# Softmax cross-attention and a quantised feed-forward layer: one order of the score halves, with three pairs of banks, for every tile

### What does this kernel compute?

```python
def reference(x, ctx_1024, ...):            # x: (2, 2048, 512), ctx_1024: (2, 77, 512), float32
    # attention: 16 heads of 32, queries from x, 77 keys and values from ctx_1024
    qh = (layernorm(x) @ Wq.T + bq).reshape(B, Nq, 16, 32).transpose(0, 2, 1, 3)
    kh = (ctx_1024 @ Wk.T + bk) ...
    vh = (ctx_1024 @ Wv.T + bv) ...
    attn = softmax(einsum('bhqd,bhkd->bhqk', qh, kh) * 32 ** -0.5)
    x = x + (einsum('bhqk,bhkd->bhqd', attn, vh) ...) @ Wo.T + bo
    # feed-forward: activations quantised with one scale for the whole tensor, weights with one per row
    xq = act_fake_quant(layernorm(x), clip_x)
    h = act_fake_quant(silu(xq @ wq8(w_gate).T) * (xq @ wq8(w_up).T), clip_down)
    return x + h @ wq8(w_down).T
```

### Which lines change?

In tiles 1 to 6, all four blocks' scores of heads 0 to 7 now come before those of heads 8 to 15, and successive halves use the pairs of banks that begin at 2, 6 and 4 in turn; before, second halves used the pair at 4 and first halves those at 2 and 6. The lists of TensorE, ScalarE and VectorE for the first part are rewritten to that order, and GpSimd follows it through halves(). The fourth transpose of x goes to bank 4 instead of 2 and stands last in TensorE's list. Some waits for exponentials move with the banks. Tile 7 keeps its order, and tile 0 its own with some waits moved.

```diff
--- before.py
+++ after.py
@@ -76,7 +76,7 @@
 BEGUN = 2
 
 
-FIRST_PAIRS = (2, 6, 4)
+PAIRS_IN_TURN = (2, 6, 4)
 
 
 COUNT = dict(
@@ -286,25 +286,20 @@
 
             return isinstance(t, int) and t == TILES - 1
 
-        def by_octets(t):
-
-            return begins(t) or ends(t)
-
         def nth_half(t, k, hf):
 
-            return SUBS * hf + k if by_octets(t) else 2 * k + hf
+            return SUBS * hf + k
 
         def halves(t):
 
-            return [(k, hf) for hf in range(2) for k in range(SUBS)] if by_octets(t) else \
-                [(k, hf) for k in range(SUBS) for hf in range(2)]
+            return [(k, hf) for hf in range(2) for k in range(SUBS)]
 
         def x_bank(t, k):
 
 
             if isinstance(t, int) and t <= 1:
                 return ps[:, 1 if t else k, :]
-            return ps[:, 2 if k == KT - 1 else 0, :]
+            return ps[:, 4 if k == KT - 1 else 0, :]
 
         def q_of(t):
 
@@ -328,9 +323,7 @@
 
             if ends(t):
                 return LAST_PAIRS[nth_half(t, k, hf)]
-            if begins(t):
-                return FIRST_PAIRS[nth_half(t, k, hf) % len(FIRST_PAIRS)]
-            return 4 if hf else 2 + 4 * (k % 2)
+            return PAIRS_IN_TURN[nth_half(t, k, hf) % len(PAIRS_IN_TURN)]
 
         def o_bank(t, k):
 
@@ -713,17 +706,22 @@
                 done(act.activation(oT[:, 0, g, :], ps[:, a_bank(t, g), :], ACT.Copy), "o_lead")
 
             def tile(t, par, first):
-                for k in range(SUBS):
-                    if first:
+                if first:
+                    for k in range(SUBS):
                         x_lead(t + 1, k)
                         exps(t, k, 1)
-                        continue
-                    if k in (0, SUBS - 1):
-                        x_lead(t + 1, k)
-                    exps(t, k, 0)
-                    if 0 < k < SUBS - 1:
-                        x_lead(t + 1, k)
-                    exps(t, k, 1)
+                else:
+                    x_lead(t + 1, 0)
+                    for k in range(SUBS - 1):
+                        exps(t, k, 0)
+                    x_lead(t + 1, 1)
+                    exps(t, 3, 0)
+                    exps(t, 0, 1)
+                    x_lead(t + 1, 2)
+                    exps(t, 1, 1)
+                    exps(t, 2, 1)
+                    x_lead(t + 1, 3)
+                    exps(t, 3, 1)
                 for s in SECOND_HALF:
                     if s[0] == "Q":
                         q_lead(t + 1, s[1])
@@ -1086,29 +1084,54 @@
                 for k in range(SUBS):
                     ln1_stats(2, 0, 2, k)
 
+            def regular_half(t, par, nth2):
+
+                def later_stats(k):
+                    if nth2 is not None:
+                        ln1_stats(t + 2, par, nth2, k)
+
+                neg_max(t, 0, 0)
+                x_trail(t + 1, 0)
+                neg_max(t, 1, 0)
+                x1(t - 1, 1 - par, 0)
+                neg_max(t, 2, 0)
+                later_stats(0)
+                inv_sum(t, 0, 0)
+                x1(t - 1, 1 - par, 1)
+                neg_max(t, 3, 0)
+                inv_sum(t, 1, 0)
+                x_trail(t + 1, 1)
+                neg_max(t, 0, 1)
+                inv_sum(t, 2, 0)
+                later_stats(1)
+                x1(t - 1, 1 - par, 2)
+                neg_max(t, 1, 1)
+                inv_sum(t, 3, 0)
+                x_trail(t + 1, 2)
+                w_max(t, 0, [0])
+                neg_max(t, 2, 1)
+                inv_sum(t, 0, 1)
+                x1(t - 1, 1 - par, 3)
+                neg_max(t, 3, 1)
+                x_trail(t + 1, 3)
+                inv_sum(t, 1, 1)
+                w_max(t, 0, [1])
+                inv_sum(t, 2, 1)
+                later_stats(2)
+                later_stats(3)
+                inv_sum(t, 3, 1)
+                w_max(t, 1, [0, 1])
+                w_inv(t, 0)
+                w_inv(t, 1)
+
             def tile(t, par, nth2, first):
                 if begins(t):
                     first_half()
-                for k in range(0 if begins(t) else SUBS):
-                    neg_max(t, k, 0)
-                    if k:
-                        inv_sum(t, k - 1, 1)
-                    if k == SUBS - 1:
-                        x_trail(t + 1, k)
-                    x1(t - 1, 1 - par, k)
-                    if k >= 2:
-                        w_max(t, 0, [k - 2])
-                    neg_max(t, k, 1)
-                    if k < SUBS - 1:
-                        x_trail(t + 1, k)
-                    if nth2 is not None:
-                        ln1_stats(t + 2, par, nth2, k)
-                    inv_sum(t, k, 0)
-                w_max(t, 1, [0, 1])
-                inv_sum(t, SUBS - 1, 1)
-                if not begins(t):
-                    w_inv(t, 0)
-                w_inv(t, 1)
+                    w_max(t, 1, [0, 1])
+                    inv_sum(t, SUBS - 1, 1)
+                    w_inv(t, 1)
+                else:
+                    regular_half(t, par, nth2)
                 for s in SECOND_HALF:
                     if s[0] == "Q":
                         q_trail(t + 1, s[1])
@@ -1442,7 +1465,7 @@
                 if isinstance(t, int) and t == 0:
                     pass
                 elif k == KT - 1 and not (isinstance(t, int) and t == 1):
-                    after(pe, "exps", t - 1, 2 * (SUBS - 2))
+                    after(pe, "exps", t - 1, 5)
                 elif k:
                     after(pe, "x_trail", t, k - 1)
                 else:
@@ -1476,8 +1499,8 @@
                 if begins(t):
                     pe.wait_ge(sem("k_trail"), KT)
                     after(pe, "q_trail", t, KT - 1 if hf else 1)
-                    if nth_half(t, k, hf) >= len(FIRST_PAIRS):
-                        after(pe, "exps", t, nth_half(t, k, hf) - len(FIRST_PAIRS))
+                    if nth_half(t, k, hf) >= len(PAIRS_IN_TURN):
+                        after(pe, "exps", t, nth_half(t, k, hf) - len(PAIRS_IN_TURN))
                 elif ends(t):
                     n = nth_half(t, k, hf)
                     if n == 0:
@@ -1488,15 +1511,14 @@
                         after(pe, "o_trail", t - 1)
                     elif n >= 3:
                         after(pe, "exps", t, max(m for m in range(n) if LAST_PAIRS[m] == LAST_PAIRS[n]))
-                elif hf and k:
-                    after(pe, "exps", t, 2 * (k - 1) + 1)
-                elif k >= 2:
-                    after(pe, "exps", t, 2 * (k - 2))
-                elif k:
+                elif nth_half(t, k, hf) >= len(PAIRS_IN_TURN):
+                    after(pe, "exps", t, nth_half(t, k, hf) - len(PAIRS_IN_TURN))
+                elif k == 1:
                     after(pe, "o_trail", t - 1)
-                else:
+                elif k == 0:
                     after(pe, "q_trail", t)
-                    after(pe, f"pT_copy{hf}", t - 1)
+                    after(pe, "pT_copy0", t - 1)
+                    after(pe, "pT_copy1", t - 1)
                 for g in (2 * hf, 2 * hf + 1):
                     for s, (a, b) in enumerate(((0, 0), (1, 0), (0, 1))):
                         for r in range(2):
@@ -1520,16 +1542,9 @@
                         after(pe, "exps", t, 3 if n < CHUNKS else 7)
                 elif n >= 4:
                     after(pe, *copy_of(n - 4)[:1], t, copy_of(n - 4)[1])
-                elif begins(t):
-                    after(pe, "exps", t)
-                    if n == 0:
-                        after(pe, "x_trail", t + 1)
-                elif n >= 2:
-                    after(pe, "exps", t)
-                else:
-                    after(pe, "exps", t, 2 * (SUBS - 2))
-                    if n == 0:
-                        after(pe, "x_trail", t + 1)
+                elif n == 0:
+                    after(pe, "exps", t, 6)
+                    after(pe, "x_trail", t + 1)
                 for k in range(SUBS):
                     if c < GH:
                         first = o * 2 * GH * KEYS + c * P
@@ -1548,6 +1563,7 @@
                 elif ends(t):
                     after(pe, "exps", t, 6)
                 else:
+                    after(pe, "exps", t)
                     after(pe, "o_trail", t - 1)
                     if begins(t):
                         landed(pe, "v_moved", V_MOVES)
@@ -1648,18 +1664,24 @@
             def tile(t, par, first):
                 if begins(t):
                     first_half()
-                for k in range(0 if begins(t) else SUBS):
-                    scores(t, par, k, 0)
-
-                    if k in (0, SUBS - 1):
-                        x_T(t + 1, 1 - par, k)
-                    if k == 0:
-                        scores(t, par, k, 1)
-                    o_proj(t - 1, k)
-                    if 0 < k < SUBS - 1:
-                        x_T(t + 1, 1 - par, k)
-                    if k:
-                        scores(t, par, k, 1)
+                else:
```

(17 more changed lines are left out.)

### What did one profiled run look like?

The page is one execution under the profiler, slowest core; times in us unless marked ns, Lnnn a source line. Parts: engine busy times, 40 slices in busy tenths (PEclk is TensorE's granted clock), DMA queues, the critical chain, the costliest instruction groups (busy, mean ns, idle before and its releaser), DMA issues.

```text
span 642.6 us, 11253 instructions
## 1 busy us (share of the span) xinstructions
PE 596.6 (93%) x3608; PEld 366.4 (57%) x3608; DVE 508.7 (79%) x1029; ACT 405.8 (63%) x1111; POOL 248.6 (39%) x294
## 2 busy tenths in 40 slices
PE   6999899989999999899987979999999989999996
PEld 4756577776767777768665544444444434343442
DVE  6979498696896986968857776888988877787986
ACT  2583596777966967778777654646565544599600
POOL 4247869478586695785534910000000000000110
PEclk9999899999999999999999998999999999999999
DMA  8802413533335235133173232111101033279657
GB/s 289 313 2 86 147 53 106 140 132 87 80 132 132 83 104 141 65 89 100 67 224 107 90 100 77 60 65 67 67 0 65 0 132 147 83 289 266 113 99 183
DMA packets 35569, 73.61 MB, mean 115 GB/s; under 512 B 20019, under 2 KB 21043, under 8 KB 30272
## 3 DMA queue, kind: packets, MB, share of 16 engines
q1 hardware_dynamic: 34304, 65.42, 30.7%
q0 software_dynamic: 1216, 7.61, 6.2%
HBM read 45.83 MB, written 22.55 MB: 106 GB/s over the span
## 4 chain that ended last, share of the span: by engine, by line
PE 49%; DVE 20%; ACT 12%; DMA 7%; issue 6%; POOL 5%; DVEq 0%; ACTq 0%; SPq 0%; POOLq 0%
PE ps L1754 20%; ACT pr L684 7%; PE ps L1471 7%; PE ps L1793 6%; PE ps L1539 3%; DVE stats L949 3%; PE ps L1570 3%; DVE nmx L991 3%; DMA out<-x1in 2%; PE ps L1556 2%; PE ps L1560 2%; PE ps L1504 1%; PE ps L1783 1%; DMA wdT<-stage 1%; POOL res L565 1%
## 5 line engine op out<-in xcount | busy, mean ns | idle before, releaser
L1754 PE MATMUL ps<-xqT,wguT 128*128 128x512 bf16 x704 | 156.5, 382 | 1.5 <-DVE hst L1337 0.8
L684 ACT ACTIVATE pr<-ps,nmx 128x77 f32<-128x77 f32 x512 | 135.6, 370 | 18.9 <-DVE nmx L991 18.4
L1754 PEld LDWEIGHTS ps<-xqT,wguT 128*128 128x128 bf16 x704 | 67.8, 98 | 86.8 <-DVE hs L1337 4.0
L843 ACT ACTIVATE sg<-ps,sgu_x 128x512 f32<-128x512 f32 x88 | 60.5, 687 | 79.1 <-PE ps L1754 73.0
L625 POOL DMA_DIRECT2D out<-x1in x7 | 6.8, 976 | 246.9 <-DVE x1in L1383 246.9
L1570 PE MATMUL ps<-wo,oT 128*128 128x512 f32 x384 | 99.5, 405 | 1.9 <-DVE oT L1020 0.7
L1471 PE MATMUL ps<-xT,wq 128*128 128x512 f32 x384 | 96.0, 399 | 2.7 <-DVE qT L981 1.2
L1471 PEld LDWEIGHTS ps<-xT,wq 128*128 128x128 f32 x384 | 69.7, 188 | 23.8 <-issue 5.0
L1570 PEld LDWEIGHTS ps<-wo,oT 128*128 128x128 f32 x384 | 69.6, 189 | 19.6 <-issue 3.2
L1793 PE MATMUL ps<-wdT,wguT 128*128 128x512 bf16 x308 | 67.2, 379 | 2.4 <-DVE wguT L1376 2.4
L559 POOL TENSOR_TENSOR pr<-pr,inv 128x512 f32<-128x512 f32 x64 | 67.4, 1054 | 5.0
(11 more groups left out here) (141 smaller groups left out, 911.4 us busy)
## 6 DMA issues: line engine op xcount, KB each, us to landing
res<-x SPq DMA_DIRECT2D x8, 1024.0 KB, 5.3
out<-res SPq DMA_DIRECT2D x8, 1024.0 KB, 4.2
x1in<-out SPq DMA_DIRECT2D x8, 1024.0 KB, 4.9
xin<-x SPq DMA_DIRECT2D x7, 1024.0 KB, 6.5
out<-x1in POOLq DMA_DIRECT2D x7, 1024.0 KB, 8.1
stage<-w_gu SPq DMA_DIRECT2D x11, 512.0 KB, 3.7
h_dram<-hst SPq DMA_DIRECT2D x22, 256.0 KB, 2.0
hs<-h_dram SPq DMA_DIRECT2D x2, 2816.0 KB, 11.5
```

Of the source, the lines that this page charges most:

```text
L684: m = act.activation(pr[:, k, h * KEYS:(h + 1) * KEYS], src, ACT.Exp, bias=nmx[:, k, at:at + 1], scale=-1.0, **sums)
L843: done(act.activation(sg[:, n % 2, :], ps[:, 2 * GU_BANK[n], :], ACT.Silu, scale=sgu_x[:, it:it + 1]), "silu")
L1754: m = pe.matmul(ps[:, 2 * GU_BANK[n] + part, :], wguT[:, k, part * I + it * P:part * I + (it + 1) * P], xqT[:, par, k, :], start=(k == 0), ...
```

### How long did it take before?

| | |
|---|---|
| time, median of 3 runs | 645.92 us (644.67 to 646.3) |
| the profiled execution: its time; span | 644.24 us; 642.6 us |
| mean granted TensorE clock | 0.994 |
| busy over the span: TensorE, VectorE, ScalarE, GpSimd | 93%, 79%, 63%, 39% |
| stretch 160.63 to 182.68 us (22.05 us): busy TensorE, VectorE, ScalarE, GpSimd | 20.27, 19.64, 19.94, 12.88 us |
| stretch 182.68 to 203.40 us (20.72 us): the same | 20.53, 14.34, 12.52, 17.35 us |

### What was expected?

No single engine was taken to limit tiles 1 to 6: TensorE ran almost gapless in the first part, VectorE set the second part's end. Six tiles at 2.7 us made 16 us more, giving 662 us, range 647 to 671.

### Did it help?

Slower: a run takes 3.5% more time than it did.

| | before | after |
|---|---|---|
| time, median | 646.11 us (4 runs) | 669.05 us (4 runs, 666.7 to 670.24) |
| ratio | | 1.0352, 95% interval 1.0318 to 1.0387 |
| the profiled execution: its time; span | 644.24; 642.6 us | 670.24; 668.6 us |
| mean granted TensorE clock | 0.994 | 0.977 |
| busy: TensorE, VectorE, ScalarE, GpSimd | 596.6, 508.7, 405.8, 248.6 us | 609.8, 514.9, 406.3, 248.9 us |

The change makes the kernel 22.9 us slower. The profiled execution of after is the longest of its four runs, so its trace shows 26.0 us.

What follows compares the result with a forecast made beforehand.

Steps and rivals of the forecast that it cites:

- the step that it put first: Tiles 1 to 6: moving x's fourth transpose to the end of TensorE's list delays the first query remainder 2.4 to 3.2 us.
- The best case that it named: VectorE clears the leftover work in its gaps, second part undelayed, removed TensorE waits count in full: 635.5 us; chance of faster 0.13.
- TensorE's removed waits: First part of tiles 1 to 6: waits of 0.58 and 1.20 us vanish, at most 10.7 us in all, but off the path.
- The early wait: TensorE's second scores wait about 0.6 us for banks 6 and 7, still held by the previous tile's output remainders.
- The fourth transpose of x as what delays: Transpose last on TensorE's list: VectorE's fourth x remainder ends near 179.7 to 180.5 us instead of 178.2, delaying the query remainder.
- The leftover work: VectorE behind the fourth x remainder: three row sums, two statistics, three weight maxima, weight inverses; 6.5 us against 5.6 before.

### Why was the prediction right, and where it missed?

It forecast 662 us, slower, within 647 to 671; the kernel took 669.05 us against 646.11. The direction, the part of the tile and the engine were right. The loss was under-sized, 16 us for 22.9, the step that it put first was not borne out, and the clock was not in the sum. The best case that it named should by its own sum be 645.92 less 10.7, 635.2 us, not 635.5.

**Main cause.** The new order leaves VectorE more work behind the last maximum of a tile: row sums of three blocks, two statistics, three weight maxima and the fourth x remainder pile up there, where it was one row sum, one statistic and two weight maxima; the second halves now end the first part together. From that maximum to the first query remainder VectorE takes 8.91 us instead of 4.46 in a regular tile. From there its list runs on to the last query remainder, which releases TensorE's output projection, and takes 13.3 us for that in tile 3, 13.2 before; so what is late at the first remainder is late at the end. The maximum itself comes 0.6 us sooner (18.87 us for 19.47 after the start of the output remainders that end the tile before), so each such tile is 3.85 us longer before its second part, and the six first parts 22.5 us in the trace. Moving three statistics and the weight maxima to earlier places of VectorE's list, where it had been waiting, with no other engine's list touched, cut the 8.91 to 6.26 us and the kernel's excess over the kernel before from 22.9 to 9.4 us. So 13.5 us of the 22.9 are shown by a run; for the rest there are the parts below, not a full account.

**TensorE's removed waits count for nothing: not tested by themselves.** It said that the 0.58 and 1.20 us which TensorE waited per tile would vanish off the path. They vanished from the trace, and the kernel got slower. But the 1.20 us did lie on the chain of waits of before, which goes from GpSimd's product (181.57) to these transposes (182.68); no run removed the waits and left VectorE's list alone.

**The early wait: right.** It said about 0.6 us for output remainders that hold banks 6 and 7; the trace shows 0.65 us. With the banks in turn alone, in the old order, the kernel took 649.03 us against 643.97, but that kernel had a second wait of 0.77 us of its own, so the 0.65 us by themselves, 3.3 us in tiles 2 to 6, have not been priced. Both waits together made a regular tile's first part 0.7 us longer.

**The fourth transpose of x as what delays: not borne out.** It put this transpose's place at the end of TensorE's list "above all", and derived the later query remainder from it. The times along that route came out near: VectorE was through with the x remainder 20.69 us after the start of the output remainders that end the tile before, where the forecast, counted from the same place, was 19.8 to 20.6. The chain of waits does run along this route, but VectorE waited only 0.41 us on it. With the transpose, its copy and its remainder put back early, the remainder started 2.3 us sooner, the query remainder still started 27.79 us after those output remainders, for 27.78 in the changed kernel, and the kernel took 667.38 us. The last maximum waits for TensorE's last scores in either case, and came 1.1 us later there; VectorE's leftover work stands behind that maximum. As 0.59 us of the 1.1 are a wait that only that kernel has, up to about 0.6 us a tile may still hang on the place of the transpose.

**The leftover work: right in kind, too small.** It reckoned 6.5 us behind the x remainder; 7.09 were measured. The difference is in the weight inverses, 1.40 us for 0.81 (see the last section). Per tile 2.7 us were forecast and 3.85 measured in a regular one: 0.6 us of the miss are the inverses, 0.5 us the x remainder, which was done that much later than the middle of its forecast.

**TensorE's clock: missing from the sum.** VectorE's lateness opened gaps in TensorE's second part, 2.04 us ahead of the last transpose of probabilities in tile 3 (the copy that it waits for stands in ScalarE's list behind work that had waited 3.39 us for VectorE), and in tiles 1, 3 and 5 the granted clock then fell to 0.50 (1.2 of 2.4 GHz) for about 3 us; with that gap filled these second parts were 1.3 to 1.6 us shorter. In tile 7 it fell too, and still did with the gaps filled. Eight matmuls of no use in that gap brought the kernel to 662.11 us, from 22.9 to 18.1 us above before. The Trainium skill, Perfetto Trace Analysis, Matmul Optimizations, says that the matmul engine scales its power with utilisation, so matmuls should run back to back in batches; the trace agrees, with 20.17 us for that second part with the gap and 18.61 with it filled.

What stays open: the feed-forward stages took 2.8 us less in the profiled execution of after. Their first 64 matmuls took 13.97 us instead of 15.62, as the granted clock was low there before (0.51 and 0.64 from 386 to 390 us) and 1.00 after; for the other 1.1 us no cause was found.

### What carries over to other kernels?

When an order is changed, ask for every engine what is left on its list after its last wait; here that, and not the waits that the change took from TensorE, made most of the loss. Work that waits for little (statistics of the next tile, weight maxima) belongs into the gaps ahead of the last wait, and each engine's list has to be laid out again for the new order. A gap on the matmul engine can cost twice, once as idle time and once as a lower clock behind it, so a gap that can't be closed may be worth filling.

### What did the hardware show that was not expected?

The weight inverses contain VectorE instructions over 128x2 numbers that take 0.17 us in most places. In the kernel with VectorE's work moved, one of them took 0.99 to 1.03 us in each of tiles 1 to 5; in tile 3 it was 1.02 us, from 187.89 to 188.91 us, beside a product on GpSimd (the first line is of VectorE's timeline, the second of GpSimd's):

```profile
187.89 1.02 DVE L907 TENSOR_SCALAR winv<-wrcp 128x2 f32<-128x2 f32 x1
187.84 1.05 POOL L552 TENSOR_TENSOR pr<-pr,inv 128x512 f32<-128x512 f32 x1
```

It ended as that ended (188.89). It stands right ahead of the first query remainder, and the 0.85 us above 0.17 are most of the 1.2 us by which that tile's first part was still longer than before (25.14 us for 23.93). In the changed kernel one took 0.46 us, from 195.50, and ended with a GpSimd product that ran from 194.89 to 195.94; with another of 0.55 us that accounts for the longer weight inverses. The Trainium skill, Trainium Architecture — The Big Picture, What this means for kernel authors, says that VectorE and GpSimd contend for a shared pair of SBUF ports and that it is an exclusive lock. These places agree with it. That this lock is the cause was not tested by a run, and in tile 3 of before such an instruction took 0.17 us beside a smaller GpSimd product, so it doesn't strike each time.
